# Semaphore increments behind waits: five sites on VectorE, GpSimd and SyncE

**Profile.** The page is one execution under the profiler, slowest core; times in us unless marked ns, Lnnn a source line. Parts: engine busy times, 40 slices in busy tenths (PEclk is TensorE's granted clock), DMA queues, the critical chain, the costliest instruction groups (busy, mean ns, idle before and its releaser), DMA issues.

```text
span 953.3 us, 23717 instructions
## 1 busy us (share of the span) xinstructions
PE 876.0 (92%) x7495; PEld 625.3 (66%) x7495; DVE 755.7 (79%) x3072; ACT 698.6 (73%) x1540; POOL 694.1 (73%) x839
## 2 busy tenths in 40 slices
PE   3768999999999999999999999999999999999984
PEld 2656666666766666666676666666667676676653
DVE  4437888888888888888888888888888888888752
ACT  3334787777887887777788788777778878877663
POOL 7000887878878787787887878778787887778840
PEclk9875999999999999999999999999999999999987
DMA  5655455555556555555455655556555565555300
GB/s 165 249 112 134 110 122 118 135 129 129 118 119 141 134 124 117 118 137 135 113 125 122 141 128 129 118 117 140 135 116 117 127 141 126 121 121 123 74 7 12
DMA packets 84804, 116.76 MB, mean 122 GB/s; under 512 B 30852, under 2 KB 34500, under 8 KB 83908
## 3 DMA queue, kind: packets, MB, share of 16 engines
q1 hardware_dynamic: 84680, 115.25, 51.5%
HBM read 9.09 MB, written 4.26 MB: 14 GB/s over the span
## 4 chain that ended last, share of the span: by engine, by line
PE 76%; DVE 7%; ACT 7%; issue 6%; DMA 2%; SPq 2%; DVEq 0%; ACTq 0%
PE m_bank L895 18%; PE o_bank L930 16%; PE s_bank L913 15%; PE b_bank L996 6%; PE l_bank L943 6%; DVE unused L718 3%; PE a_bank L975 3%; PE b_bank L1015 3%; PE m_bank L876 2%; ACT inv_sum L578 2%; ACT log_sum L570 2%; ACT probs L530 2%; PE a_bank L964 2%; PE a_bank L965 2%; DVE nm_parts L729 1%
## 5 line engine op out<-in xcount | busy, mean ns | idle before, releaser
L718 DVE CUSTOM_DVE_ANT_0 unused<-m_bank,causal 128x512 bf16<-128x512 f32 (+3 forms) x1024 | 456.5, 484 | 97.4 <-PE m_bank L895 87.2
L530 ACT ACTIVATE probs<-s_bank 128x512 f32<-128x512 f32 x640 | 370.4, 597 | 87.0 <-PE s_bank L913 86.5
L456 POOL TENSOR_SCALAR_AFFINE_SELECT probs<-probs 128x640 f32<-128x640 f32 (+2 forms) x384 | 173.8, 485 | 205.2 <-ACT probs L530 204.9
L895 PE MATMUL m_bank<-stack 98*128 98x512 f32 (+3 forms) x1024 | 306.3, 361 | 15.2 <-DVE row_max L718 8.8
L913 PE MATMUL s_bank<-stack 100*128 100x512 f32 (+3 forms) x1024 | 273.3, 329 | 21.9 <-ACT probs L530 21.8
L895 PEld LDWEIGHTS m_bank<-stack 98*128 98x128 f32 x1024 | 177.1, 193 | 154.2 <-issue 101.3
L337 POOL TENSOR_TENSOR tail<-probs 128x768 f32<-128x768 f32 x124 | 227.6, 1836 | 10.3
L913 PEld LDWEIGHTS s_bank<-stack 100*128 100x128 f32 x1024 | 185.7, 192 | 45.4 <-issue 28.9
L930 PE MATMUL o_bank<-probs,values 128*32 128x512 f32 (+3 forms) x2048 | 190.7, 445 | 2.4 <-DVE mixed L761 2.4
L340 POOL TENSOR_TENSOR tail<-tail,probs 128x512 f32<-128x512 f32 x124 | 159.3, 1285 | 9.7
L343 POOL TENSOR_TENSOR tail<-tail,probs 128x256 f32<-128x256 f32 x124 | 90.9, 733 | 9.7
(11 more groups left out here) (104 smaller groups left out, 1112.7 us busy)
## 6 DMA issues: line engine op xcount, KB each, us to landing
stack<-nat SPq DMA_DIRECT2D x768, 128.0 KB, 2.3
stack<-codes_scratch SPq DMA_DIRECT2D x3, 2048.0 KB, 9.1
out_dram<-out_sb SPq DMA_DIRECT2D x32, 128.0 KB, 2.3
probs<-codes_scratch SPq DMA_DIRECT2D x4, 256.0 KB, 5.9
probs<-codes_scratch SPq DMA_DIRECT2D x1, 1024.0 KB, 10.8
stack<-nm_rows SPq DMA_DIRECT2D x64, 16.0 KB
probs<-in_L_attn_Wq_dram SPq DMA_DIRECT2D x2, 64.0 KB, 4.4
probs<-in_L_attn_Wk_dram SPq DMA_DIRECT2D x2, 64.0 KB, 3.9
```

Of the source, the lines that this page charges most:

```text
L456: ins = pool.affine_select(out=part, in_=part, compare_op=ALU.is_ge, fill=0.0, base=0, pattern=[[0, width], [1, P]], channel_multiplier=-1)
L530: act.activation(probs[:, g, half, k, :], s_bank[idx % 2][:], ACT.Exp).then_inc(exp_done, 1)
L718: ins = dve.tensor_tensor_reduce(out=unused[:, r % 2, col:col + extent * P], in0=src[:, col:col + extent * P], in1=causal[:, SEQ - extent ...
L895: ins = pe.matmul(dst[:, col:col + extent * P], st[0:ALIBI_ROWS, 0, head, diag:diag + P], st[0:ALIBI_ROWS, 1, head, 0:extent * P], start=T ...
```

**Timings so far.**

| | before |
|---|---|
| time, median of 3 | 955.86 us |
| profiled execution, its own time | 955.0 us |
| its span | 953.3 us |
| TensorE busy | 876.0 us, 92% |
| VectorE busy | 755.7 us, 79% |
| ScalarE busy | 698.6 us, 73% |
| GpSimd busy | 694.1 us, 73% |

**Computes.**

```python
h = tanh(concat(emb1[x // 128], emb2[x % 128]) @ W.T + b)
def attn(x):                                   # 8 heads of 32
    q, k, v = x @ Wq, x @ Wk, x @ Wv           # split into heads
    wei = q @ k.T * 32 ** -0.5 + slope * (s - t)
    wei = softmax(where(s <= t, wei, -inf))
    return concat_heads(wei @ v) @ Wo + bo
h = h + attn(layernorm(h))
h = h + layernorm(h) @ weight.T + bias
```

**Modification.** The helper `hold` and its three semaphores go, and so do its five calls. No wait is taken out or moved otherwise, and no other instruction changes. `maxima` runs 640 times; the two moments, `diagonals` (four times) and `load_stacks` (twice) run for each sequence.

```diff
-        held = {e: sem(f"held_{n}") for n, e in (("sp", mybir.EngineType.SP), ("pool", mybir.EngineType.Pool),
-                                                 ("dve", mybir.EngineType.DVE))}
...
-        def hold(eng):
-
-            eng.sem_inc(held[eng.engine], 1)
...
                     await_count(sp, s_ready, STEPS * (n - 2) + UNIT_BANKS * (g + 1))
-                    hold(sp)
                     sp.wait_ge(qk_split, 4 * n + 2 * g + 2)
...
                     pool.wait_ge(exp_done, STEPS * n + PAIR_BANKS * (pair + 1))
-                    hold(pool)
                     banks = probs[:, g, half, :, :]
...
                 dve.wait_ge(m_ready, STEPS * row.b + r + 1)
-                hold(dve)
 
                 for hh, extent, col in bank_blocks(k):
...
                     dve.wait_ge(bn2_done, n + 1)
                     await_count(dve, rstd2_done, n)
-                    hold(dve)
...
                     dve.wait_ge(bn1_done, n + 1)
                     await_count(dve, rstd1_done, n)
-                    hold(dve)
```

**Estimate beforehand.** The prediction took TensorE to bound the kernel. It put the gain from blocked maxima at 5 to 10 us, took 8 us, and so forecast 955.9 - 8 = 948 us, between 936 and 958.

**Outcome.** Change in run time: -0.55%.

With all the increments out the kernel takes 949.93 us (median of 8, 948.51 to 950.97) against 954.72 us (median of 8) for the kernel before on the same chips: a ratio of 0.9945, with a 95% interval of 0.993 to 0.996. That is 4.8 us less.

A forecast was written before the change was run, and what follows sets the result against it.

The forecast's parts named there:

- faster by over 0.5%: Outcome for the whole kernel's time: more than 0.5% quicker than before, given a chance of 0.62.
- within 0.5%: Outcome for the whole kernel's time: no more than 0.5% from the time before, given a chance of 0.27.
- TensorE bounds the kernel: Whole kernel: TensorE busy 876 of 953 us, 76% of the last-ending chain; only waits where it lacks work count.
- A wait with an increment behind it: VectorE's maxima behind a matmul: 0.18 us against 0.03 us for a plain wait; about 0.15 us less if blocked.
- One or two blocked maxima a sequence: VectorE's maxima, 3% of the chain, 0.9 us a sequence: 5 to 10 us gained, 8 us taken; ceiling 20 us.
- GpSimd reacts sooner too: GpSimd's waits: quicker reaction as well, but no wait for it in the chain's rows; no gain counted.
- The way to a slower kernel: Some five banks a sequence where VectorE leads: 0.08 us lost each, 13 us, for 969 us; slower kernel's chance 0.11.

**Why the forecast held, and why its reason did not.**

The forecast was 948 us, for a gain of 8 us; measured were 949.9 us and a gain of 4.8 us, 0.5%, at the edge between "faster by over 0.5%" and "within 0.5%". The time lies in the range, but by luck: another mechanism brought it than the one forecast. The main cause is that GpSimd's adds end 0.1 us earlier in each sequence, and small VectorE instructions that wait for those adds end earlier with them. With GpSimd's increment alone taken out the kernel took 950.3 us, the same gain within the interval.

- **TensorE bounds the kernel, and only waits count where it has run out of work.** Right in the main. TensorE is busy for 870 of 948 us with the change. It stood idle for some 0.18 us in each sequence before one bank of scores, behind VectorE, both before and after. But its busy time held waits too: for the same 7495 matmuls it is 876 us before, 870 us after, and 859 us with the maxima's increment alone taken out, at the same mean granted clock (0.97).
- **A wait with an increment behind it reacts in 0.18 us, a plain one in 0.03 us.** Right. Without the increment the maxima start 0.04 us behind the matmul.
- **One or two blocked maxima a sequence stand on the path, and each gives its 0.15 us to the end: 5 to 10 us.** This is the step that failed. There are two such places, and VectorE does come 0.15 us earlier to both. But behind the maxima stand small VectorE instructions (the layer norm's shift of 4 elements a partition, the split of the maxima in two of 16), and GpSimd's adds run there. A small instruction that starts ahead of the add takes 0.16 to 0.18 us; one that starts behind it lasts until the add ends. With the whole change the shift starts 0.07 us behind GpSimd's add, grows from 0.62 to 0.68 us and ends with the add; the split's first half grows from 0.50 to 0.65 us. VectorE's 0.15 us is used up inside those durations.
- **GpSimd reacts sooner too, but no wait for it shows in the chain.** So GpSimd's share was put at nothing, and that hid the main cause. The chain has indeed no such row, but a wait of this kind has no row of its own: it is in the duration of a VectorE instruction that would take 0.16 us alone. What the change won is that GpSimd's adds end 0.1 us earlier: the distance between sequences fell from 26.51 to 26.40 us, 3.6 us over 31 sequences, and 1.2 us more came before the first.
- **The whole change is the sum of its parts.** Implied by adding up reactions, and far off. With the maxima's increment alone taken out the kernel took 933.0 us (0.9783 of the kernel before, 0.9753 to 0.9813): VectorE's shift and the split's first half then start 0.02 and 0.05 us ahead of GpSimd's adds, take 0.16 and 0.17 us, and the distance is 25.87 us. With all but GpSimd's increment out the kernel took 937.0 us, at 25.88 us. Making GpSimd quicker as well puts its adds ahead again and costs 0.52 us a sequence: 949.9 us with all of them out. With GpSimd's increment put back fourfold the kernel took 937.2 us: whether GpSimd comes 0.1 or 0.34 us later makes no difference there, as long as its adds come second. Some 0.43 us of the 0.52 us lie at the split, for with one of the two adds beside it moved elsewhere the kernel took 940.8 us while the shift still waited.
- **The way to a slower kernel: maxima that carry their own wait no longer start beside the accumulator read before them.** Not so. In the changed kernel the next bank's maxima start with the read, both at 508.17 us.

That GpSimd's add is what the small instructions wait for was shown by that same move in the changed kernel: the split's second half went from 0.66 to 0.17 us, and the half beside the add that stayed kept its 0.65 us. The Trainium skill, "SBUF — State Buffer", section "Who interferes with whom", has the rule: VectorE instructions with two SBUF inputs, or in a mode that uses both of its ports, share a port pair with GpSimd, and whichever issues first holds it for its whole instruction. The traces agree for VectorE behind GpSimd, with the starts and ends above. That GpSimd waits for VectorE they do not show (its add takes 0.75 us behind the shift, 0.74 us ahead of it), nor the port itself.

**What to carry to other kernels.**

A VectorE instruction of a few elements that takes 0.6 us is waiting: look which GpSimd instruction ends where it ends, since the profile counts this as busy time and names no releaser. Before making an engine quicker, look which instruction of another engine it will overtake; here the small instructions' start 0.03 to 0.06 us ahead of the adds instead of 0.07 to 0.11 us behind them is worth 0.52 us in each sequence, 949.9 against 937.0 us. Take the sites of a change one at a time, since two that each gain can together give most of it back.

**What the runs showed of the hardware.**

An increment that follows a wait in the instruction stream delays the instruction behind it by about 0.15 us on VectorE (0.19 us behind TensorE with it, 0.04 us without, medians over the blocked banks) and 0.1 us on GpSimd (0.17 and 0.07 us behind ScalarE). Four increments make 0.41 us on GpSimd, 0.08 us for each further one. An instruction of the maxima itself is no shorter or longer for it (0.69 us for 512 elements either way).

A VectorE `scalar_tensor_tensor` of 128x4 with both inputs in SBUF took 0.16 us ahead of a GpSimd add and up to 0.68 us behind one; a one-input `tensor_scalar` of 128x16 took 0.17 us and up to 0.65 us. I had not expected the second, which reads one tensor only; in which mode it ran no trace shows. GpSimd's 128x256 tail add takes 0.72 to 0.78 us, whichever starts first.
